# Row 7's r input mixed before its product, and its transposes moved, in a macaron block kernel on one Trainium2 core

### What does this kernel compute?

```python
x = x + 0.5 * ffn(layernorm(x))          # gates f, i, g; the cell c runs over the 8 rows
x = x + attn(layernorm(x))               # below
x = x + 0.5 * ffn(layernorm(x))          # the same weights again
return x

def attn(x):
    xn = layernorm(x) * ln_w + ln_b
    prev = shift(xn)                     # xn one position earlier, zero ahead of the first
    xk = xn * tmk + prev * (1 - tmk)
    xv = xn * tmv + prev * (1 - tmv)
    xr = xn * tmr + prev * (1 - tmr)
    k, v, r = xk @ Wk.T, xv @ Wv.T, sigmoid(xr @ Wr.T)
    S[t] = sigmoid(decay_w) * S[t-1] + k[t] * v[t]     # a scan along the positions
    return x + r * (S @ Wo.T)
```

### What does the change do?

For row 7 alone, r takes three products in place of six. Its input xr is made ahead of the product, in bank 1: ScalarE writes xn * tmr from the transposed z (xr_part), VectorE adds the shifted row times 1 - tmr (mix_r), ScalarE takes the high part (xr_high) and VectorE the low part (xr_rest). Row 7's z transposes go to bank 0 and stand between v and r of row 6, and what follows them (a, a_hi on ScalarE, a_lo on VectorE) moves ahead as well. GpSimd splits the unmixed Wr and makes two columns of scales, once, behind the first pass (r_unmixed). The four elementwise steps of xr stand in row 6's turn.

```diff
@@ -38,6 +38,7 @@
 EPS = 1e-5
 
 WARM = 2
+MIXED_ROWS = [7]
 ADDED = [2, 4, 6]
 ADD_AT = {0: [2, 4], 2: [6]}
 
@@ -82,7 +83,11 @@
         c_sum = sb("c_sum", [P, N])
         z_rows = sb("z_rows", [P, 2, NT, P])
         res = sb("res", [P, 2, NT, P])
-        a = sb("a", [P, N])
+        a_padded = sb("a", [P, N + 2])
+        a = a_padded[:, 2:]
+        xr_hi, xr_lo = sb("xr_hi", [P, N], F32R), sb("xr_lo", [P, N], F32R)
+        wr_hi, wr_lo = sb("wr_hi", [P, P], F32R), sb("wr_lo", [P, P], F32R)
+        mix_scale = sb("mix_scale", [P, 2])
         a_hi, a_lo = sb("a_hi", [P, 2, N + 2], F32R), sb("a_lo", [P, 2, N + 2], F32R)
         k_sb, kv, s_sb = sb("k_sb", [P, N]), sb("kv", [P, N]), sb("s_sb", [P, N])
         r_sb, ro = sb("r_sb", [P, N]), sb("ro", [P, N])
@@ -136,6 +141,10 @@
         def half_cols(hf):
             return slice(hf * HALF, (hf + 1) * HALF)
 
+        def mixed_rows_up_to(t):
+
+            return sum(n <= t for n in MIXED_ROWS)
+
         def flat(tile):
             return tile.rearrange("p n d -> p (n d)")
 
@@ -244,10 +253,22 @@
                 wait(act, "t1", t + 1)
                 wait(act, "a_lo", t)
                 wait(act, "r_mm", t - 1)
-                ps = ps_t if t < 2 else ps_r
+                ps = ps_t if t < 2 or t in MIXED_ROWS else ps_r
+                wait(act, "xr", mixed_rows_up_to(t - 1))
                 sc_e.activation(a[:], ps[:], ACT.Identity, scale=V["ln_w"], bias=V["ln_b"]).then_inc(s("a"), 1)
                 sc_e.activation(a_hi[:, par, 2:], ps[:], ACT.Identity, scale=V["ln_w"],
                                 bias=V["ln_b"]).then_inc(s("a_hi"), 1)
+
+            def xr_part(t):
+                wait(act, "mix_scale", 2)
+                wait(act, "k", t)
+                sc_e.activation(ps_k[:], ps_t[:], ACT.Identity, scale=mix_scale[:, 0:1],
+                                bias=mix_scale[:, 1:2]).then_inc(s("xr_part"), 1)
+
+            def xr_high(t):
+                wait(act, "xr", mixed_rows_up_to(t))
+                wait(act, "r_mm", t - 1)
+                sc_e.activation(xr_hi[:], ps_k[:], ACT.Copy).then_inc(s("xr_hi"), 1)
 
             def tanh1_half(hf):
                 wait(act, half_name("h1_mm", hf), 1)
@@ -285,8 +306,11 @@
                 now = t < T
                 nxt = t + 1 < T
                 before = t >= 1
+                mixed_next = t + 1 in MIXED_ROWS
                 if t == 0:
                     z1(1, 1)
+                elif mixed_next:
+                    z1(t + 1, qpar)
                 elif t > 1 and nxt:
                     z1(t + 1, qpar, range(NT // 2))
                 if now:
@@ -298,6 +322,9 @@
                         seed(t + 4)
                 if t == 0:
                     a1(1, 1)
+                elif mixed_next:
+                    a1(t + 1, qpar)
+                    xr_part(t + 1)
                 elif nxt:
                     z1(t + 1, qpar, range(NT // 2 if t > 1 else 0, NT))
                 if t == 1:
@@ -309,12 +336,14 @@
                               range(NT) if 0 < tp < T - 1 else range(NT // 2), shared=tp in (0, T - 1))
                 if now and t != 1:
                     sigmoid_r(t)
+                if mixed_next:
+                    xr_high(t + 1)
                 if t + 4 < T:
                     tanh1(t + 4)
                 if before:
                     wait(act, "t2", tp + 1)
                     sc_e.activation(x_hi[:, tp], ps_t[:], ACT.Copy).then_inc(s("x2_hi"), 1)
-                if nxt and before:
+                if nxt and before and not mixed_next:
                     a1(t + 1, qpar)
                 if before:
                     for g in range(GATES):
@@ -460,8 +489,16 @@
                         sc0(t + 2, t % 2)
                 mix_part(t)
 
+            def r_unmixed():
+                g_e.tensor_scalar(wr_hi[:], w_t[:, 10], 1.0, 0.0, ALU.mult, ALU.add).then_inc(s("wr_hi"), 1)
+                g_e.tensor_tensor(mix_scale[:, 0:1], V["ln_w"], V["tmr"], ALU.mult).then_inc(s("mix_scale"), 1)
+                g_e.tensor_tensor(mix_scale[:, 1:2], V["ln_b"], V["tmr"], ALU.mult).then_inc(s("mix_scale"), 1)
+                pool.wait_ge(s("wr_hi"), 1)
+                g_e.tensor_tensor(wr_lo[:], w_t[:, 10], wr_hi[:].bitcast(F32), ALU.subtract).then_inc(s("wr_lo"), 1)
+
             for t in range(T):
                 slot0(t, t % 2)
+            r_unmixed()
 
             def res1(t, par):
                 x_row = x1[:, t % 3]
@@ -574,6 +611,7 @@
                                   ALU.subtract).then_inc(s("x0_lo"), 1)
 
             v_e.memset(zeros[:], 0.0)
+            v_e.memset(a_padded[:, 0:2], 0.0)
             v_e.memset(a_hi[:, :, 0:2].bitcast(F32), 0.0)
             v_e.memset(a_lo[:, :, 0:2].bitcast(F32), 0.0).then_inc(s("pad_ready"), 1)
 
@@ -695,6 +733,16 @@
                 v_e.tensor_tensor(a_lo[:, par, 2:], a[:], a_hi[:, par, 2:].bitcast(F32),
                                   ALU.subtract).then_inc(s("a_lo"), 1)
 
+            def mix_r(t):
+
+                wait(dve, "xr_part", mixed_rows_up_to(t))
+                v_e.scalar_tensor_tensor(out=ps_k[:], in0=a_padded[:, 1:N + 1], scalar=tm_rest[:, 2:3], in1=ps_k[:],
+                                         op0=ALU.mult, op1=ALU.add).then_inc(s("xr"), 1)
+
+            def xr_rest(t):
+                wait(dve, "xr_hi", mixed_rows_up_to(t))
+                v_e.tensor_tensor(xr_lo[:], ps_k[:], xr_hi[:].bitcast(F32), ALU.subtract).then_inc(s("xr_lo"), 1)
+
             def front1_half(hf):
 
                 tiles = half_tiles(hf)
@@ -789,11 +837,17 @@
                     front1(3, 1)
                 elif nxt2:
                     stats1(t + 2, par)
+                mixed_next = t + 1 in MIXED_ROWS
+                if mixed_next:
+                    low_a(t + 1, qpar)
+                    mix_r(t + 1)
                 if now:
                     wait(dve, "o_mm", t + 1)
                     wait(dve, "r", t + 1)
                     wait(dve, "t3", t)
                     v_e.tensor_tensor(ro[:], ps_o[:], r_sb[:], ALU.mult).then_inc(s("ro"), 1)
+                if mixed_next:
+                    xr_rest(t + 1)
                 if t == 0:
                     front1(2, 0)
                     stats1(2, 0)
@@ -994,9 +1048,13 @@
                 wait(pe, "z1", t + 1)
                 if t < 2:
                     wait(pe, "a", t)
+                elif t not in MIXED_ROWS:
+                    wait(pe, "r", t)
+                if t in MIXED_ROWS:
+                    wait(pe, "x2_lo", t - 2)
+                    ps = ps_t
                 else:
-                    wait(pe, "r", t)
-                ps = ps_t if t < 2 else ps_r
+                    ps = ps_t if t < 2 else ps_r
                 transpose4(ps, z_rows[:, par]).then_inc(s("t1"), 1)
 
             def mixed(dst, j, par, done):
@@ -1052,6 +1110,7 @@
                 wait(pe, "a_lo", t + 1)
                 wait(pe, "k", t)
                 wait(pe, "h1", min(t + 4, T))
+                wait(pe, "xr_lo", mixed_rows_up_to(t))
                 mixed(ps_k[:], 0, par, "k_mm")
 
             def slot1(t, par):
@@ -1077,7 +1136,14 @@
                     if t >= 2 and nxt2:
                         wait(pe, "x1", t + 3)
                     mixed(ps_v[:], 1, par, "v_mm")
-                    mixed(ps_r[:], 2, par, "r_mm")
+                    if t + 1 in MIXED_ROWS:
+                        t1(t + 1, qpar)
+                    if t in MIXED_ROWS:
+                        wait(pe, "wr_lo", 1)
+                        wait(pe, "r", t)
+                        product3(ps_r[:], wr_hi[:], wr_lo[:], xr_hi[:], xr_lo[:], True, True).then_inc(s("r_mm"), 1)
+                    else:
+                        mixed(ps_r[:], 2, par, "r_mm")
                 if now:
                     if t + 4 < T:
                         wait(pe, "seed", t + 1)
@@ -1105,12 +1171,13 @@
                         wait(pe, "a_hi", 2)
                     else:
                         wait(pe, "x2_lo", tp)
+                        wait(pe, "xr_part", mixed_rows_up_to(t + 1))
                     transpose4(ps_t, y_rows[:, qpar]).then_inc(s("t2"), 1)
                 if before and not now:
                     wait(pe, "c2_lo", tp)
                     wait(pe, "ig2", tp)
                     gates_c(tp, (0, 1))
-                if nxt and before:
+                if nxt and before and t + 1 not in MIXED_ROWS:
                     t1(t + 1, qpar)
                 if t == 0:
                     k_row(1, 1)
```

### Where does the old version spend its time?

How to read it: one execution, slowest core, us unless ns; L and a number is a source line. 1 busy time by engine, 2 the same in 40 slices (tenths; PEclk the granted TensorE clock), 3 DMA queues, 4 the chain that set the end, 5 groups by cost and what they waited for, 6 DMA issues and landing times.

```text
span 167.6 us, 2920 instructions
## 1 busy us (share of the span) xinstructions
PE 154.6 (92%) x859; PEld 123.9 (74%) x859; DVE 135.2 (81%) x388; ACT 112.9 (67%) x231; POOL 107.5 (64%) x204
## 2 busy tenths in 40 slices
PE   6979899999999799889999999999999999998990
PEld 2669898998887677468788787787687775866780
DVE  2989999987988668799979789899696795955683
ACT  3577888988645693579769686796785925533660
POOL 1895587667735696968888979979889494410000
PEclk9999999999999999999999999999999999999999
DMA  5940000000000000000000000000000000000058
GB/s 175 345 169 2 4 2 0 2 4 0 0 0 6 0 0 0 0 0 0 6 0 0 2 0 4 2 0 0 0 0 0 4 2 0 2 0 0 4 198 303
DMA packets 2897, 5.18 MB, mean 31 GB/s; under 512 B 449, under 2 KB 449, under 8 KB 2881
## 3 DMA queue, kind: packets, MB, share of 16 engines
q1 hardware_dynamic: 2592, 4.72, 7.8%
q10 hardware_dynamic: 288, 0.27, 0.5%
HBM read 2.89 MB, written 2.10 MB: 30 GB/s over the span
## 4 chain that ended last, share of the span: by engine, by line
PE 54%; POOL 19%; DVE 11%; issue 10%; DMA 2%; ACT 1%; DVEq 0%; POOLq 0%
PE bank L859 11%; PE bank L860 10%; PE bank L861 10%; PE bank L865 7%; POOL ig L457 5%; POOL sc L396 4%; PE bank L1092 4%; PE bank L1132 3%; PE bank L1129 3%; PE bank L1130 3%; POOL sc L365 2%; DVE X L849 2%; DMA X<-x 2%; POOL mix L436 1%; DVE x L685 1%
## 5 line engine op out<-in xcount | busy, mean ns | idle before, releaser
L173 ACT ACTIVATE y_rows<-X,sc 128x128 f32<-128x128 f32 x52 | 21.6, 484 | 14.1 <-POOL sc L367 10.6
L859 PE MATMUL bank<-c_hi,wc_hi 128*128 128x256 f32 (+1 forms) x68 | 22.8, 336 | 0.2 <-DVE c_lo L667 0.2
L860 PE MATMUL bank<-c_hi,wc_lo 128*128 128x256 f32 (+1 forms) x68 | 21.8, 320 | 0.0
L861 PE MATMUL bank<-c_lo,wc_hi 128*128 128x256 f32 (+1 forms) x68 | 21.7, 319 | 0.0
L472 POOL TENSOR_SCALAR res<-x,sc 128x128 f32<-128x128 f32 x32 | 21.0, 668 | 0.2 <-POOL sc L377 0.2
L859 PE MATMUL bank<-a_hi,mix_hi 128*128 128x512 f32 (+1 forms) x52 | 20.0, 385 | 0.3 <-DVE a_lo L719 0.3
L860 PE MATMUL bank<-a_hi,mix_lo 128*128 128x512 f32 (+1 forms) x52 | 19.7, 379 | 0.0
L861 PE MATMUL bank<-a_lo,mix_hi 128*128 128x512 f32 (+1 forms) x52 | 19.6, 378 | 0.0
L365 POOL TENSOR_TENSOR sc<-sc,minus_half 128x4 f32<-128x4 f32 (+1 forms) x16 | 18.1, 1130 | 1.3
L457 POOL TENSOR_TENSOR ig<-gate 128x256 f32<-128x256 f32 x16 | 11.9, 742 | 10.3 <-ACT gate L222 9.1
L222 ACT ACTIVATE gate<-bank,v_cols 128x256 f32<-128x256 f32 x42 | 16.6, 468 | 2.3 <-PE bank L861 2.3
(11 more groups left out here) (152 smaller groups left out, 435.2 us busy)
## 6 DMA issues: line engine op xcount, KB each, us to landing
X<-x SPq DMA_DIRECT2D x8, 256.0 KB, 5.0
out<-X SPq DMA_DIRECT2D x8, 256.0 KB, 2.2
w_t<-weights SPq DMA_DIRECT2D x2, 256.0 KB, 4.9
w_t<-weights ACTq DMA_DIRECT2D x1, 256.0 KB, 3.9
v_cols<-vectors ACTq DMA_DIRECT2D x1, 5.5 KB, 2.9
```

What stands on the lines that cost most here:

```text
L173: i = sc_e.activation(dst[:, n], src[:, n], ACT.Identity, scale=sc[:, ln, par, scale_at, n:n + 1], bias=sc[:, ln, par, bias_at, n:n + 1])
L859: t_e.matmul(dst, w_hi, r_hi, start=start, stop=False, skip_group_check=shared)
L860: t_e.matmul(dst, w_lo, r_hi, start=False, stop=False, skip_group_check=shared)
L861: return t_e.matmul(dst, w_hi, r_lo, start=False, stop=stop, skip_group_check=shared)
```

### How fast was the old version?

| what | value |
|---|---|
| time, median of 3 executions | 170.15 us (170.05 to 171.29) |
| the profiled execution: its own time, its span | 169.38 us, 167.6 us |
| busy TensorE (PE) | 154.6 us, 92% |
| busy VectorE (DVE) | 135.2 us, 81% |
| busy ScalarE (ACT) | 112.9 us, 67% |
| busy GpSimd (POOL) | 107.5 us, 64% |
| mean granted TensorE clock | 0.999 of full speed |

### What was expected?

The prediction took TensorE to bound rows 6 and 7. Row 7's turn would begin 0.65 us late and be 0.70 us shorter, cancelling to within 0.1 us: 170.1 us, range 169.2 to 170.9 us.

### What happened to the run time?

The edit hardly moved the run time (+0.42%).

The changed kernel took 170.48 us (median of 20 executions, 169.66 to 172.66) against 169.94 us before (median of 20 beside them). The ratio is 1.0042, with an interval of 1.0023 to 1.0061, so the change made the kernel slower by 0.4 to 1.0 us. The ratio is formed from the fast executions alone (172.66 us is not one of them) and is not the quotient of the two medians, which is 1.0032. No gain is left of the three products.

A forecast was written before the change was run, and what follows sets the result against it.

The forecast's parts named there:

- the price in row 6's turn: Row 6's turn: moved transposes (0.48 us) and xr's low part end x_lo near 132.0, starting row 7's turn 0.65 us late.
- three steps of 0.69 us: VectorE in row 6's turn: ro, xr's low part (sized like ro), then x_lo, said to end near 132.0 us.
- the way to a still slower kernel that the prediction named: ScalarE's sigmoid of row 6 ends beyond 130.07 us, so ro, x_lo and all behind slip, to about 170.9 us.
- the gain of 0.70 us: Row 7's r on TensorE: three products of about 0.23 us each leave the chain of waits, 0.70 us in all.

### Why was the prediction wrong?

The prediction was 170.1 us, no change: row 7's turn would begin 0.65 us late, because its transposes stand ahead of row 6's Wo product, and would be 0.70 us shorter, because r has three products fewer; the two would cancel. The kernel became slower, by a ratio of 1.0042 (1.0023 to 1.0061). That 170.48 us is near 170.1 us says little for the sum, since both of its terms are small beside 170 us: the first was 0.14 us too large and the second about 0.65 us.

**The main cause.** The cell products of row 6 (the part of the gates that takes the cell) need c_lo of row 5, the low part of the cell. c_lo ends a fixed 5.88 us after x_lo of row 5, the low part of the input of the second pass's gates, in the kernel before as in the changed one. Between the two lie the gates on TensorE and ScalarE, ig (the product of the gates i and g) on GpSimd, and fc (the gate f times the old cell), c and c_hi on VectorE. The change makes x_lo 0.50 us later (9.66 us behind row 6's first k product in place of 9.16 us) and shortens only TensorE's own work in those 5.88 us. Before, TensorE came to the cell products only 0.04 us after c_lo had reached it (137.33 us against 137.29 us, when it loaded their weights). Now it waits for c_lo, with 0.50 us recorded as idle, and the delay of x_lo goes into the end but for those 0.04 us: from row 6's first k product to the cell products there were 15.14 us before and 15.60 us after, 0.46 us more. With the part of xr taken out and only the transposes moved, that distance was 15.53 us; with ig moved to VectorE in the changed kernel, which shortens the fixed stretch to 5.31 us, it was 15.07 us.

**What held: the price in row 6's turn.** The prediction said 0.65 us; 0.51 us was measured, of which 0.41 us came with the moved transposes alone. Before, they ran where TensorE had to wait anyway, between the transposes of the second pass and x_lo. Ahead of the Wo product they cost nearly their full time (0.44 us), and in their old place TensorE now idles 0.35 us for ro, as the prediction had said (about 0.3 us). The other 0.10 us is xr's low part, which VectorE makes ahead of x_lo; the prediction had put 0.48 us on the transposes and about 0.17 us on that step. Its sum has a slip: three steps of 0.69 us from 130.07 us end at 132.14 us and not near 132.0 us, so by its own terms the price was 0.79 us. GpSimd's new operations ran from 48.66 to 49.68 us, in idle time, and delayed nothing, as the prediction said. ScalarE's sigmoid was in time (ended at 129.53 us, the Wo product near 129.7), so the way to a still slower kernel that the prediction named was not taken.

**The step that failed: the gain of 0.70 us.** The prediction saw that c_lo had ended at 137.23 us, hardly ahead of TensorE at 137.33 us, and yet counted three products as time gained. It kept c_lo where it was, on the ground that VectorE loses a_lo from that stretch and that the later gates take this back. But c_lo does not hang on how much VectorE has to do there; it hangs on x_lo, through the gates, ig, fc and c. x_lo moved by 0.50 us, so c_lo did too. From x_lo to the cell products TensorE's own work took 5.98 us and the way over c_lo 5.94 us (5.88 us, and 0.06 us from its end to TensorE). The change took 0.70 us from the first alone, so the second set the end, and at most 0.04 us could be gained. Three products taken from the kernel before (those of row 7's r for the shifted row), with nothing else changed, brought 0.05 us; three products put back into the changed kernel cost 0.02 us.

**Why VectorE's free time did not help.** Before, a_lo, the sum for row 6 and its statistics kept VectorE busy until it began fc at 134.60 us. VectorE before, timeline of fc and c of row 5:

```profile
134.60 0.72 DVE L640 TENSOR_TENSOR fc<-gate,c 128x512 f32<-128x512 f32 x1
135.35 0.69 DVE L748 TENSOR_TENSOR c<-fc,ig 128x512 f32<-128x512 f32 x1
```

GpSimd before, ig of row 5:

```profile
133.47 1.30 POOL L525 TENSOR_TENSOR ig<-gate 128x512 f32<-128x512 f32 x1 [2.33 <-issue]
```

In the changed kernel VectorE had been idle for 0.73 us when fc began at 134.35 us, 2.72 us after the end of x_lo in place of 3.25 us. But ig ran on GpSimd from 133.76 to 135.06 us, and fc took 1.25 us in place of 0.72 us. In both, fc ends 0.54 to 0.55 us after ig, and c begins 0.57 to 0.58 us after it. So c is timed by ig and not by VectorE's load. The Trainium skill says, on the page "SBUF — State Buffer", section "SBUF: two separate sides", that a VectorE operation with two SBUF inputs and a GpSimd operation that reads SBUF take the port pair that they share as an exclusive lock, for the whole instruction. The trace agrees in kind: fc, with two SBUF inputs, ends at the same distance from ig whether it starts 0.17 us before ig's recorded end or 0.71 us before it. It does not agree in size: a step that is fully blocked until ig's recorded end would end its own 0.69 us behind it, and fc ends 0.15 us sooner. Which of the two recorded times is at fault is not shown. With ig on VectorE, ahead of fc, fc took 0.69 us.

**What stays open.** The stretch from row 6 to the end of the span accounts for about 0.5 us of the loss (0.46 us at the cell products, 0.06 us behind them, and spans are given to 0.1 us only). The medians differ by 0.54 us, and the ratio stands for 0.7 us. The executions of both kernels fall into groups by time: 9 of 20 at 169.3 to 169.6 us, 9 at 169.9 to 170.2 and 2 above 171 before, and 7 at 169.7 to 169.9 us, 8 at 170.2 to 170.7 and 5 above 171 after. The medians of the first groups are 0.29 us apart and those of the second 0.40 us. So what goes beyond 0.5 us seems to come with the larger number of long executions; whether the change makes them more frequent was not settled.

The kernel makes TensorE wait for c_lo ahead of all nine cell products, though six of them read only c_hi, which ended at 136.79 us in the changed kernel, ahead of the end of r. Whether a wait for c_hi alone, with c_lo waited for at the first product that reads it, would bring back part of the three products, no run here shows.

### What carries over to other kernels?

An engine that is busy to the last slice can still have a second way of nearly its length beside it; taking work from it is worth only the gap between the two, here 0.04 us by the trace and 0.05 us when tried, and that gap is to be read before a saving is counted. When a change also moves the point at which both ways begin, the delay counts in full but for that gap, and the saving beyond it does not count. Work that fills a wait is free where it stands, and costs nearly its whole time (here 0.41 of 0.44 us) when it is moved ahead of the work that others wait for.

### What did the runs show of the hardware?

An elementwise step on VectorE can have a duration that is set by another engine: the same 128x512 fc took 0.72 us before and 1.25 us in the changed kernel for row 5, and ended 0.54 to 0.55 us after GpSimd's ig both times. It did so in all ten turns of the two kernels in which GpSimd makes ig, with durations of 0.71, 0.72, 0.88 and 1.25 us. Starting it earlier changed its duration and not its end.

The profiled executions differ by up to 2.2 us ahead of row 6's first k product, which came between 121.97 and 124.13 us, though nothing ahead of it differs but a few small operations: the added write of two columns on VectorE ended at 1.39 us, where VectorE then idled 2.07 us for the first input, and GpSimd's added steps ran in idle time. In the changed kernel with six products, TensorE's granted clock fell to 0.50 of full speed, which is 1.2 GHz, for some 3 us of the start-up, behind two waits of 0.48 us and 0.35 us for y_rows; in the kernel before, behind waits of 0.23 us and 0.17 us, it stayed at 2.4 GHz. The changed kernel's profiled execution waited 0.38 us and 0.35 us and kept 2.4 GHz too, so what makes the clock fall is not shown here. Nor does the granted clock always show a slow start: in the kernel with the transposes moved alone, three 256-column products took 0.99 us from 7.91 us on with a granted clock of 1.00, the length of 0.98 us that they have at 0.50 in the kernel with six products, where the changed kernel has 0.59 us. The stretches of the start-up (from:to, length, TensorE busy and instructions, granted clock, share of DMA, GB/s), first of the kernel before, then of the changed kernel with six products:

```profile
9.00:10.00 1.00, 0.79 (x7) 1.00 1.03 399
10.00:11.00 1.00, 1.00 (x10) 1.00 0.15 55
```

```profile
8.00:9.00 1.00, 0.65 (x5) 0.84 1.04 399
9.00:10.00 1.00, 1.00 (x5) 0.50 0.93 356
10.00:11.00 1.00, 1.00 (x6) 0.50 0.06 23
11.00:12.00 1.00, 1.00 (x7) 0.50 0.00 0
```
